# One bias product a group, early searches one in four groups, and a new order on TensorE in the second edge stage

### What is the reference?

```python
def _scatter_mean(x_t, src, dst, n):
    agg = segment_sum(x_t[src], dst, n)
    deg = segment_sum(ones_like(dst), dst, n)
    return agg / clip(deg, 1.0)[:, None]
# first network, x0 = x
x = relu(_layer_norm(_scatter_mean(x0 @ W1 + b1, src, dst, n), g1, be1))
x = relu(_layer_norm(x + _scatter_mean(x @ W2 + b2, src, dst, n), g2, be2))
y = x @ Wo + bo + x0
x = _layernorm(x0 + y)
# second network, col = dst, u[batch] is one row for all nodes
e_aggr = segment_sum(edge_attr, col, n) / maximum(cnt, 1.0)
h = concatenate([x, e_aggr, u[batch]], axis=1) @ V1 + c1
h = relu(batch_norm(h, gamma, beta))
out = _layernorm(x + h @ V2 + c2)
```

### What does the change do?

Bias: the bias rows become a [24, 4 x 128] block-diagonal array (24 = 6 parts x 4 tiles), built on VectorE in the prologue; the degrees are stored in DRAM by group, six rows each, and are loaded as one [24, 128] tile. One product of 512 columns then gives the bias of all four tiles, and the four products with W1 or W2 add to it. The twelve small DMAs that spread the bias rows, and TensorE's wait for them, go. Edge moments: a column of ones stands beside the edge part of `ye`, so that four products with 97 columns replace four with 96 and four with one. Early searches: `LEAD` becomes 11, and each loop of four groups in stage a holds one search, its parts in the bodies 0 (row, compare), 1 (look_up), 2 (signs) and 3 (find). In stage b, TensorE does `look_up` and then `outp` behind `sums`, and VectorE does `find` behind the scans rather than at the end. More groups of stage b stand unrolled behind its loop (`peel=3`).

```diff
-    deg_s = nc.dram_tensor("degree_by_slot", [2, EP], bf16).ap()
+    DR = 6 * TG
+    deg_s = nc.dram_tensor("degree_by_group", [GROUPS, 6, GE], bf16).ap()
...
-        b1_rows = sb("b1_rows", [6, D], bf16)
-        b2_rows = sb("b2_rows", [6, D], bf16)
+        b1_rows = sb("b1_rows", [DR, TG, D], bf16)
+        b2_rows = sb("b2_rows", [DR, TG, D], bf16)
...
-            b_row = [tb(f"b_row{k}", [1, D]) for k in range(2)]
+            b_all = [tb(f"b_all{k}", [DR, D]) for k in range(2)]
+            b_part = tb("b_part", [DR, D], bf16)
+            b_own = tb("b_own", [DR, D])
+            part_is = tb("part_is", [DR, 3])
+            tile_is = tb("tile_is", [DR, TG])
...
-                (b_row[0][:, :], line(b1)), (b_row[1][:, :], line(b2)), (wo[:, :], Wo), (bo_bc[:, :], bcast(bo)),
+                (b_all[0][:, :], line(b1).to_broadcast([DR, D])),
+                (b_all[1][:, :], line(b2).to_broadcast([DR, D])), (wo[:, :], Wo), (bo_bc[:, :], bcast(bo)),
...
+            def store_degrees(eng, k):
+
+                eng.dma_start(deg_s[:, k, :].rearrange("g (h n) -> g h n", h=2), deg_parts[:, k % 2, :]
+                              ).then_inc(deg_kept, 16)
...
-                    for k in range(2):
-                        sp.dma_start(deg_s[k:k + 1, :].rearrange("o (q n) -> (o q) n", n=2 * P),
-                                     deg_parts[:, k, :]).then_inc(deg_kept, 16)
+                    for k in range(3):
+                        store_degrees(sp, k)
...
-                    for row, parts in zip(b_row, b_parts):
+                    dve.wait_ge(ident_ok, 1)
+                    step(dve.tensor_reduce(tile_is[:, :], ident[0:DR, 0:DR].rearrange("p (m j) -> p j m", j=TG),
+                                           mybir.AxisListType.X, ALU.add))
+                    dve.wait_ge(part_ok, 1)
+                    for rest, rows in zip(b_all, (b1_rows, b2_rows)):
                         for k in range(3):
-                            step(dve.tensor_copy(parts[:, k, :], row[:, :]))
-                            last = dve.tensor_tensor(row[:, :], row[:, :], parts[:, k, :], ALU.subtract)
-                            step(last)
+                            step(dve.tensor_copy(b_part[:, :], rest[:, :]))
+                            if k == 0:
+                                step(dve.tensor_scalar(b_own[:, :], b_part[:, :], part_is[:, 0:1], None, ALU.mult))
+                            else:
+                                step(dve.scalar_tensor_tensor(b_own[:, :], b_part[:, :], part_is[:, k:k + 1],
+                                                              b_own[:, :], ALU.mult, ALU.add))
+                            if k < 2:
+                                step(dve.tensor_tensor(rest[:, :], rest[:, :], b_part[:, :], ALU.subtract))
+                        for j in range(TG):
+                            last = dve.tensor_scalar(rows[:, j, :], b_own[:, :], tile_is[:, j:j + 1], None, ALU.mult)
+                        step(last)
...
+        def load_degrees(sp, degr, more_in, n, b):
+
+            sp.dma_start(degr[b][:, :], deg_s[bass.ds(n, 1), :, :].rearrange("o d (j n) -> (o d j) n", n=P)
+                         ).then_inc(more_in[b], 16)
...
         SEARCH = 5
-        LEAD = 6
+        LOOPS_A = GROUPS // NB - 1
+        LEAD = LOOPS_A
+        assert LEAD % NB == NB - 1
...
+        def searched(n, b, f):
+
+            if isinstance(n, int) and n < LEAD:
+                return n, 0, n + 1, n
+            before = LEAD // NB + (0 if b == LEAD % NB else 1)
+            used = (f - before) + (LEAD if b == 0 else 0)
+            return n, b, used, max(n - NB + 1, LEAD) if isinstance(n, int) else n - NB + 1
...
-        EARLY = GROUPS - LEAD + 1
-
-        def early(n):
-
-            return unit(n - EARLY) if isinstance(n, int) and n >= EARLY else None
+        def early(t, b):
+
+            n, at, f = t
+            if at != b or isinstance(n, int) and n >= NB:
+                return None
+            return searched(0, 0, 1) if isinstance(n, int) else (f - 1, 0, f, f - 1)
...
 
                         wait(sp, z_done, n - NB + 1)
                         hold(sp)
-                        for k in range(2):
-                            sp.dma_start(degr[b][3 * k:3 * k + 3, :], deg_s[k:k + 1, bass.ds(n * GE, GE)]
-                                         .to_broadcast([3, GE])).then_inc(more_in[b], 16)
+                        load_degrees(sp, degr, more_in, n, b)
...
-                        if early(t[0]):
-                            load_src_row(sp, *early(t[0]))
+                        if early(t, 0):
+                            load_src_row(sp, *early(t, 0))
                         staged(GROUPS, store, t, -2)
...
+                    sp.wait_ge(deg_kept, 16 * 6)
                     for n in range(3):
                         more_rows(*unit(n))
-                    for to, parts in ((b1_rows, b_parts[0]), (b2_rows, b_parts[1])):
-                        for k in range(6):
-                            sp.dma_start(to[k:k + 1, :], parts[:, k % 3, :]).then_inc(b_spread, 16)
                     pipeline(sp, GROUPS, body)
-                    load_src_row(sp, *early(GROUPS))
+                    load_src_row(sp, *searched(*unit(LEAD)))
                     for n in range(GROUPS - 2, GROUPS):
                         store(*unit(n))
-                    load_src_row(sp, *unit(LEAD))
...
-                        pe.wait_ge(more_in[b], 32 * f)
+                        pe.wait_ge(more_in[b], 16 * f)
                         wait(pe, n_done, n - 1)
+                        pe.matmul(psZ[b % 2][:, :], degr[b][:, :], b1_rows[:, :, :].rearrange("k t d -> k (t d)"),
+                                  start=True, stop=False)
                         for j in range(TG):
-                            o = psZ[b % 2][:, j * D:(j + 1) * D]
-                            pe.matmul(o, aT[b][:, j * P:(j + 1) * P], w1[:, :], start=True, stop=False)
-                            last = pe.matmul(o, degr[b][:, j * P:(j + 1) * P], b1_rows[:, :], start=False,
-                                             stop=True)
+                            last = pe.matmul(psZ[b % 2][:, j * D:(j + 1) * D], aT[b][:, j * P:(j + 1) * P],
+                                             w1[:, :], start=False, stop=(j == TG - 1))
                         last.then_inc(z_done, 1)
 
                     def body(t):
                         staged(GROUPS, sums, t, 1)
                         product(*t)
-                        if early(t[0]):
-                            look_up(pe, *early(t[0]))
+                        if early(t, 1):
+                            look_up(pe, *early(t, 1))
                     sums(*unit(0))
-                    pe.wait_ge(b_spread, 16 * 12)
                     pipeline(pe, GROUPS, body)
-                    look_up(pe, *early(GROUPS))
...
-                        if early(t[0]):
-                            compare(act, *early(t[0]))
-                            signs(act, *early(t[0]))
+                        if early(t, 0):
+                            compare(act, *early(t, 0))
+                        if early(t, 2):
+                            signs(act, *early(t, 2))
...
-                    compare(act, *early(GROUPS))
-                    signs(act, *early(GROUPS))
-                    compare(act, *unit(LEAD))
+                    compare(act, *searched(*unit(LEAD)))
...
-                        if early(t[0]) and early(t[0])[0]:
-                            find(*early(t[0] - 1))
+                        if early(t, 3):
+                            find(*early(t, 3))
...
-                    for n in range(GROUPS - 1, GROUPS + 1):
-                        find(*early(n))
...
-            degr = tb("degr", [6, GE], bf16)
+            degr = tb("degr", [DR, P], bf16)
...
-            ye = tb("ye", [P, TG, YW])
+            ye = tb("ye", [P, TG, YW + 1])
...
-                        for k in range(2):
-                            sp.dma_start(degr[b][3 * k:3 * k + 3, :], deg_s[k:k + 1, bass.ds(n * GE, GE)]
-                                         .to_broadcast([3, GE])).then_inc(more_in[b], 16)
+                        load_degrees(sp, degr, more_in, n, b)
...
-                        staged(GROUPS, lambda *m: load_src_row(sp, *m), t, LEAD + 1)
+                        staged(GROUPS, lambda *m: load_src_row(sp, *searched(*m)), t, LEAD + 1)
...
-                    pipeline(sp, GROUPS, body, peel=2)
+                    pipeline(sp, GROUPS, body, peel=3)
...
-                        pe.wait_ge(more_in[b], 64 * f + (16 if is_last(n) else 0))
+                        pe.wait_ge(more_in[b], 48 * f + (16 if is_last(n) else 0))
                         wait(pe, v_done, n)
+                        pe.matmul(psZ[:, :], degr[b][:, :], b2_rows[:, :, :].rearrange("k t d -> k (t d)"),
+                                  start=True, stop=False)
                         for j in range(TG):
```

(91 more changed lines are left out.)

1 line of the change is left out of this document (removed).

### What did one profiled run look like?

How to read it: one execution, slowest core, us unless ns; L and a number is a source line. 1 busy time by engine, 2 the same in 40 slices (tenths; PEclk the granted TensorE clock), 3 DMA queues, 4 the chain that set the end, 5 groups by cost and what they waited for, 6 DMA issues and landing times. The chain is left out here.

```text
span 1674.1 us, 37733 instructions
## 1 busy us (share of the span) xinstructions
PE 1395.7 (83%) x9169; PEld 1230.2 (73%) x9169; DVE 1266.5 (76%) x4825; ACT 1114.2 (67%) x3112; POOL 704.2 (42%) x687
## 2 busy tenths in 40 slices
PE   1788887668888788888846888869999999999998
PEld 0555565457766676677745766759999999999998
DVE  4677776546567756757738999939999999999997
ACT  0344443646666756757637999917888888888887
POOL 2777776067677767767750000002222222222221
PEclk9999999997889958969967999969999999999999
DMA  2788888254444434434319999734444444444441
GB/s 63 251 286 306 300 300 287 63 142 127 123 130 131 131 102 128 135 119 130 109 51 380 345 348 348 263 128 172 175 177 177 176 176 176 176 176 176 176 177 60
DMA packets 185176, 309.58 MB, mean 185 GB/s; under 512 B 48236, under 2 KB 116708, under 8 KB 182162
## 3 DMA queue, kind: packets, MB, share of 16 engines
q1 hardware_dynamic: 150508, 239.02, 41.8%
q0 software_dynamic: 21952, 43.39, 8.7%
q10 hardware_dynamic: 12666, 26.61, 4.1%
HBM read 207.79 MB, written 106.16 MB: 188 GB/s over the span
## 5 line engine op out<-in xcount | busy, mean ns | idle before, releaser
L1492 POOL TENSOR_TENSOR hb_d<-F_d,c_bc 128x640 f32<-128x640 f32 (+1 forms) x79 | 121.4, 1537 | 664.4 <-DVE F_d L1606 664.4
L507 POOL DMA_INDIRECT xg_b<-x_by_slot,idx_b x196 | 187.7, 958 | 134.1 <-ACT idx_b L499 67.4
L507 POOL DMA_INDIRECT xg_a<-in_x,idx_a x196 | 195.5, 997 | 72.5 <-issue 56.1
L519 POOL DMA_INDIRECT y_e_by_node<-ye_b,pidx_b x196 | 195.5, 997 | 65.9 <-issue 63.8
L1552 ACT ACTIVATE aH_d<-psH_d,bn_shift,bn_scale 128x320 f32<-128x320 f32 x314 | 182.4, 614 | 60.9 <-ACT o_d L1575 36.8
L1336 PE MATMUL psG<-H_c 128*128 128x225 f32 (+1 forms) x782 | 171.2, 366 | 57.3 <-ACT H_c L1307 57.3
L1336 PEld LDWEIGHTS psG<-H_c 128*128 128x128 f32 (+1 forms) x782 | 143.9, 192 | 84.6 <-ACT H_c L1307 55.2
L1534 PE MATMUL psO_d<-v,aH_d 128*128 128x128 f32 x1564 | 193.7, 279 | 1.1 <-ACT aH_d L1552 1.1
L1534 PEld LDWEIGHTS psO_d<-v,aH_d 128*128 128x128 f32 x1564 | 189.0, 191 | 1.6 <-issue 1.2
L1575 ACT ACTIVATE o_d<-v_d,nmr_d,r_d 128x128 f32<-128x128 f32 x391 | 159.3, 482 | 40.9 <-DVE nmr_d L1648 40.9
L1307 ACT ACTIVATE H_c<-H_c,h_s,h_r 128x128 f32<-128x128 f32 x391 | 158.5, 481 | 0.0
(11 more groups left out here) (221 smaller groups left out, 3879.3 us busy)
## 6 DMA issues: line engine op xcount, KB each, us to landing
y_e_by_node<-fill_ye SPq DMA_DIRECT2D x23, 1904.0 KB
F_c<-y_e_by_node SPq DMA_DIRECT2D x78, 560.0 KB, 4.9
F_d<-y_e_by_node SPq DMA_DIRECT2D x78, 560.0 KB, 4.0
xb_c<-in_x SPq DMA_DIRECT2D x78, 320.0 KB, 3.7
xb_d<-in_x SPq DMA_DIRECT2D x78, 320.0 KB, 2.8
out<-o_d ACTq DMA_DIRECT2D x78, 320.0 KB, 2.2
x_by_slot<-x_a SPq DMA_DIRECT2D x49, 256.0 KB, 5.6
x1r_b<-x_by_slot SPq DMA_DIRECT2D x49, 256.0 KB
```

Of the source, the lines that this page charges most:

```text
L507: pool.indirect_dma_start(rows[b][:, j, :], None, table, bass.IndirectOffsetOnAxis(ap=idx[b][:, j:j + 1], axis=0)).then_inc(gat[b], 16)
L519: pool.indirect_dma_start(table, bass.IndirectOffsetOnAxis(ap=idx[b][:, j:j + 1], axis=0), rows[b][:, j, :], None, bounds_check=top, oob_i ...
L1492: pool.tensor_tensor(hb[b][0:pr, 0:rr, :], F[b][0:pr, 0:rr, 0:D], bc(c2_bc[0:pr, :], pr, rr), ALU.add).then_inc(hb_done, 1)
```

### How fast was the old version?

| what | value |
|---|---|
| median of 3 runs | 1700.27 us (1682.56 to 1719.1) |
| the profiled execution | 1676.21 us, its span 1674.1 us |
| stage a, 100 to 200 us: PE, DVE, ACT, POOL busy; DMA share | 87%, 78%, 45%, 77%; 0.88 (298 GB/s) |
| 290.0 to 334.2 us: POOL busy | 0% |
| stage b, 500 to 600 us: PE, DVE, ACT, POOL busy; DMA share | 81%, 68%, 67%, 76%; 0.45 |
| granted PE clock: stage a, stage b (400 to 800 us), from 1050 us on | 1.00, 0.79 to 0.86, 0.97 |

### What happened to the run time?

Change in run time: +7.0%.

The kernel after takes 1810.83 us (median of 4 runs, 1809.99 to 1812.96), against 1696.81 us before (4 runs of the comparison); the ratio is 1.070, with a 95% interval of 1.063 to 1.078. Executions of the kernel before scatter (1682.56 to 1719.1 us), and its slowest, which fall into a slow state of the chip, are left out of all ratios, so that a ratio differs a little from that of the medians. The kernel after is 7% slower, where 1671 us, 1.7% under the 1700.27 us then known, was forecast.

A forecast was written before the change was run, and what follows sets the result against it. GpSimd was taken to set the pace in both edge stages. Early searches -23, filling and draining -7 and row traffic +3 gave -27 us, so 1673, leaning to 1671 for TensorE's lower clocks; range 1650 to 1694 us.

The forecast's parts named there:

- a ring as the way to the other side: Second edge stage: VectorE and ScalarE loop of 9.4 us and handovers; if 11 us, 45 groups lose 0.7 each, 1705 us.
- slower by over 2%: Whole kernel: outcome given chance 0.06, against 0.41 for faster by over 2% and 0.53 for within 2%.
- The term that failed: Second edge stage, VectorE: moments to shift, taken as 3.6 us of the 9.4 us loop.
- The other terms of the ring: Second edge stage: norm 1.65, index copies 0.4, compare 1.3, signs 1.5 and find 0.9 us.
- Early searches in the first stage, -23 us forecast: Between the edge stages: searches spread over the first loop hide behind gathers; 45.05 us pause becomes some 22, 23 us gained.
- the bytes of the rows: Eleven search rows, 0.2 MB each, compete with the gathers at 300 GB/s: about 3 us lost if half shows.
- GpSimd without a break in the second stage: Second edge stage: four gathers and four scatters a group issued back to back, 10.3 us a group, set the pace.
- -7 us forecast for its filling and draining: Second edge stage: GpSimd waits 5.90, 2.43 and 1.46 us filling, 6.47 draining; shorter TensorE program returns about half, 7 us.
- TensorE's 9.3 us a group: Second edge stage: TensorE gets through a group in 9.3 us, 2.0 of it idle behind a relu.
- TensorE's busy time was off the path: Both edge loops: most of what the change takes off TensorE does not shorten the loops.

### Why was the prediction wrong?

**The main cause: two moves that close a ring across TensorE, VectorE and ScalarE in the second edge stage.** With both moves (output product behind the look-up on TensorE, find ahead of the moments on VectorE) that stage took 677.6 us. With neither it took 514.4, with the find early alone 545.5, with the output product late alone (and the find behind the moments, one execution) 532.4. Alone they cost 31 and 18 us, together 163; the whole kernel took 1649.4 us without them and 1810.8 with both. The ring of one group, in us from link to link in the trace after: residual to bias product 1.27 (the product overwrites the tile in PSUM, TensorE's output memory, that the residual reads, and waits for it), on to the output product, behind weights product, sums and look-up, 4.86, on to `rows_y`, in which VectorE adds the bias to that product, 1.24, on to the norm on ScalarE 1.01, compare 1.75, signs 1.22, find 1.63, next residual 1.17. That is 14.15 us, and GpSimd, which could issue a group in 10.3 us, waits for it. Searches end 11 groups before the stage does. There the ring is open, and in the same trace GpSimd goes at 10.3 us a group (gathers at 938.91 and 949.19). The granted clock does not explain the loss: from 500 to 600 us it was 0.80 with both moves and 0.80 with the find early alone.

The Trainium skill ("PSUM — Partial Sum Buffer", Engine vs sequencer instructions) says that ScalarE, VectorE and GpSimd take their instructions strictly first in, first out. The trace agrees: the reciprocal had its root ready and stood 4.9 us behind `rows_y`. The Trainium skill ("Perfetto Trace Analysis", Roofline) says that low use of the matmuls and of HBM together points to stalls and dependencies. The trace fits that, as far as busy shares show use: from 500 to 600 us TensorE was busy 58% and the DMA engines 32%.

**The step that failed.** The prediction named a ring as the way to the other side, but added it up as 9.4 us and handovers, put it at 11 us at most, priced that at 1705 us, and gave slower by over 2% a chance of 0.06. The term that failed is VectorE's stretch from the moments (residual and statistics) to the shift, taken as 3.6 us (the shift is the mean times the reciprocal root, and the norm on ScalarE needs it). That is about what its instructions last back to back (3.7 us in the trace after), with no wait among them. In that stretch stands `rows_y`, which waits for the output product, and the change had just put that product behind weights product, sums and look-up of a later group. The stretch measured from residual to norm is 8.4 us (602.49 to 610.87). The other terms of the ring added up to 5.75 us and measured 5.77. With `rows_y` moved behind the shift, and both moves kept, the kernel took 1718 us (one execution), 93 us less than after. The prediction's ring has terms of VectorE and ScalarE only, while the diff moved work on TensorE.

**Early searches in the first stage, -23 us forecast.** The forecast was that GpSimd's pause between the stages would shrink from 45 to 22 us, at no cost to the loop. It did shrink, to 25.3 us, but the loop grew by 22.5 us: each compare stood for 5.5 us on ScalarE for a row that had been requested in the same body (55.3 us in ten waits), and the index copies for the gathers stood behind it. With the output product put back and the compare one body later, the kernel took 1666.8 us, against 1681.6 with the output product put back alone, and the last gather came at 289.6 instead of 310.1 us. The second stage then began at 320.2 us, against 334.2 before the change: 14 of the 23 us came. The prediction had priced the bytes of the rows, 3 us (eleven times 0.2 MB at 300 GB/s are 7.3 us, half of that 3.7), and not the wait for them on an engine that others queue behind. The bytes cost nothing that shows: the DMA share rose with the gathers, from 0.77 to 0.86.

**GpSimd without a break in the second stage, -7 us forecast for its filling and draining.** That it has no break was read from too short a window. In the kernel before, between 400 and 700 us, it waited for ScalarE's indices for 15.2 us in five waits (one of them, 2.43 us, had been counted to the filling), where the granted clock was 0.72 and 0.73. TensorE's 9.3 us a group were as local: from 600.49 to 615.27 us it took 14.8, busy for 13.2 of them at a granted clock of 0.50, and set the pace. With both moves undone, and the rest of the change kept, those waits came to 0.6 us, the longest pauses of filling and draining went from 5.90 and 6.47 us to 5.27 and 1.46 (a shorter one of 1.46 in the filling was gone), the stage took 514.4 us against 544.1, and the kernel 1649.4 against 1685.0 us (ratio 0.982, 0.978 to 0.985). So the 7 us were about right for what they were meant for, and the waits in the middle were left out. That less work on TensorE took them away fits the rows, but how the 29.7 us divide among bias product, column of ones and earlier searches was not measured.

**What held.** The node stages did not move (794.7 against 795.8 us from the first load of the third stage on). In the kernel after, TensorE's busy time was off the path: it is 112 us less, and the kernel's median 114 us more.

### What carries over to other kernels?

When an instruction is moved in one engine's order, walk every ring that passes it: from each wait to the instruction that releases it, and from there back through all that stands ahead of that one on its own engine, until an instruction of the next group is reached. A pipeline stage that reads an old result (here the output of two groups back) belongs behind the instructions that others are waiting for. And a wait for a load belongs at least one body behind its issue if the engine that waits also feeds the limiting engine.

### What was not expected of the hardware?

Stage a ran with a granted clock of 1.00 before (100 to 200 us) and of 0.69 after, and yet its products did not get slower: the mean transpose took 434 ns before and 372 ns after (60 to 280 us). Four transposes took 1.11 us in the stage before, and 0.60 or 1.06 us after. So a granted clock of 1.00 stood beside the slower of the two paces, and durations of equal instructions told more. Why that is stays open. In stage b before, the granted clock of stretches of 50 us between 400 and 700 us went from 0.72 to 0.92, and GpSimd's five stops for indices lay in the two lowest: an engine that is off the path on average need not be in every stretch.
